# Moving first head loads and row scatters around a mixture-of-experts layer, with the weights rounded in three batches

## The diff under test

- Chunk batches 3 to 7 scatter the rows of batches 0 to 4: batch 0's first six instructions in chunk batch 3, nine instructions in batch 4, nine in batch 5, the rows of batch 3 in batch 6, those of batch 4 in batch 7. Before, they scattered the rows of batches 0 to 3, and those of batch 4 followed behind chunk batch 7.
- The gate weights are rounded and split in chunk batches 1 to 3 in parts of 1366 columns, before in batches 1 to 6 in parts of 704. The down weights are scaled at three experts a batch instead of two.
- VectorE computes the low part of quad 0 (`ff_low(0)`) ahead of the weights of chunk batch 7, and the second half of those weights and what follows them moves behind steps 0 and 1 of the feed-forward.
- The outgoing queries of head batch 0 are issued one quad later in SyncE's program, behind the loads of quad 19.
- On POOL the gather of batch 2 comes behind the first loads of heads, so that it and the gather of batch 3 follow them. The combine of batch 2 moves from steps 36 to 39 of the feed-forward into four places of the first head batch.

```diff
@@ -57,6 +57,7 @@
 N_EARLY, N_CONST = 6, 11
 
 COMBINE_STEPS = (28, 32, 35, 39, 43)
+FIRST_COMBINED = ((2, 0), (2, 1), (3, 0), (3, 1))
 COMBINED = ((8, 0), (8, 1), (9, 1), (10, 0))
 
 STEPS = G * T
@@ -101,7 +102,7 @@
         grid_at = [sum(GRID[:k]) for k in range(len(GRID) + 1)]
         over128, lower, block_no, place8 = (grid[:, grid_at[k]:grid_at[k + 1]] for k in range(4))
         wstage = sb("wstage", [P, 3 * UNITS * P])
-        W_PART = 704
+        W_BATCHES, W_PART = 3, 1366
         wh, wl = sb("wh", [P, NE, 2 * HID], F32R), sb("wl", [P, NE, 2 * HID], F32R)
         whf, wlf = (w[:, :, :].rearrange("p e h -> p (e h)") for w in (wh, wl))
         wd = sb("wd", [P, NE, HID])
@@ -367,10 +368,10 @@
                 for q in range(q0, q1):
                     if q + 2 < q1:
                         rows_in(q + 2)
+                    if f == 0 and q == q1 - 3:
+                        queries_out(0)
                     if q >= q0 + 2:
                         rows_out(q - 2)
-                    if f == 0 and q == q1 - 4:
-                        queries_out(0)
                     if f == 0 and q == q1 - 3:
                         keys_out(0)
                 rows_out(q1 - 2)
@@ -622,6 +623,10 @@
                 route_regions(i)
                 route_places(i, bank[2])
                 route_slots(i)
+
+            def ff_low(q):
+                dve.wait_ge(m["xh_ready"], q + 1)
+                dve.tensor_tensor(xl[:, q % 2, :], bank[5][:, :], xh[:, q % 2, :], ALU.subtract).then_inc(m["xl_ready"], 1)
 
             def chunks_batch(i):
 
@@ -648,9 +653,12 @@
                     input_statistics(i + 2)
                 if i >= 1:
                     chunks_out(i - 1)
+                if i == B - 1:
+                    ff_low(0)
                 chunk_weights(i, 0)
-                chunk_weights(i, 1)
-                chunks_summed(i, 0)
+                if i < B - 1:
+                    chunk_weights(i, 1)
+                    chunks_summed(i, 0)
 
             input_statistics(0)
             constants()
@@ -662,9 +670,11 @@
             def chunks_beside(s):
 
                 if s == 0:
+                    chunk_weights(B - 1, 1)
+                    chunks_summed(B - 1, 0)
+                if s == 1:
                     chunks_summed(B - 1, 1)
                     attention_columns(B - 1)
-                if s == 1:
                     route_logits(B - 2, bank[7])
                     route_top(B - 2)
                 if s == 2:
@@ -697,7 +707,7 @@
                     block_places(1)
                 if s == 14:
 
-                    dve.wait_ge(m["wl_ready"], B - 2)
+                    dve.wait_ge(m["wl_ready"], W_BATCHES)
                     dve.wait_ge(m["wd_ready"], NE)
                     dve.memset(wstage[:, 2 * UNITS * P:], 0.0).then_inc(m["zeroed"], 1)
                     dve.memset(mpad[1][:, :, :, :].rearrange("p t h c -> p (t h c)").bitcast(F32), 0.0).then_inc(m["zeroed"], 1)
@@ -706,10 +716,6 @@
                     dve.memset(va[:, :, :, HD:HD + 1], 1.0).then_inc(m["ones_ready"], 1)
 
 
-            def ff_low(q):
-                dve.wait_ge(m["xh_ready"], q + 1)
-                dve.tensor_tensor(xl[:, q % 2, :], bank[5][:, :], xh[:, q % 2, :], ALU.subtract).then_inc(m["xl_ready"], 1)
-
             def ff_product(p):
                 dve.wait_ge(m["gel_done"], p + 1)
                 two = 2 * (p % 2)
@@ -724,7 +730,8 @@
 
             def feed_forward(f, beside):
                 q0, q1, n = ff_steps(f)
-                ff_low(q0)
+                if f:
+                    ff_low(q0)
                 for s in range(n + 2):
                     if s % 2 == 0 and q0 + s // 2 + 1 < q1:
                         ff_low(q0 + s // 2 + 1)
@@ -826,6 +833,8 @@
                         finish_at(i - 1, at, prepare)
                     if prepare:
                         prepare_at(i + 1, at)
+                    if i == 0 and at in FIRST_COMBINED:
+                        combine(0, 2, FIRST_COMBINED.index(at))
                     if at in COMBINED and i <= 4:
                         combine(0, i + 3, COMBINED.index(at))
 
@@ -836,8 +845,6 @@
                     combine(0, 0)
                 if 30 <= s < 34:
                     combine(0, 1, s - 30)
-                if 36 <= s < 40:
-                    combine(0, 2, s - 36)
                 if s == 28:
                     prepare_at(0, (0, 0))
                     prepare_at(0, (0, 1))
@@ -940,10 +947,9 @@
 
                 part = slice((i - 1) * W_PART, min(i * W_PART, 2 * UNITS * P))
                 copy(whf[:, part], wstage[:, part]).then_inc(m["wh_ready"], 1)
-                if i <= NE // 2:
-                    for e in (2 * i - 2, 2 * i - 1):
-                        act_e.activation(wd[:, e, :], wstage[:, 2 * UNITS * P + e * HID:2 * UNITS * P + (e + 1) * HID], ACT.Copy,
-                                         scale=pes[:, e:e + 1]).then_inc(m["wd_ready"], 1)
+                for e in range(3 * i - 3, min(3 * i, NE)):
+                    act_e.activation(wd[:, e, :], wstage[:, 2 * UNITS * P + e * HID:2 * UNITS * P + (e + 1) * HID], ACT.Copy,
+                                     scale=pes[:, e:e + 1]).then_inc(m["wd_ready"], 1)
 
             def chunks_batch(i):
 
@@ -951,7 +957,7 @@
                 chunks_exponentials(i, 0)
                 if i + 1 < B:
                     normalised(i + 1, "in", "normed")
-                if 1 <= i < B - 1:
+                if 1 <= i <= W_BATCHES:
                     weights_rounded(i)
                 if i >= 2:
                     routed_exponentials(i - 2)
@@ -1207,13 +1213,13 @@
                                    expd[:, t, :].rearrange("p (m k) -> p m k", k=CHUNK),
                                    wgt[:, t, :].unsqueeze(2).to_broadcast([P, NC, CHUNK]), ALU.mult).then_inc(m["weighted"], 1)
 
-            SPREAD = {3: ((0, 0, 6),), 4: ((0, 6, 8), (1, 0, 4)), 5: ((1, 4, 8), (2, 0, 2)), 6: ((2, 2, 8),), 7: ((3, 0, 8),)}
+            SPREAD = {3: ((0, 0, 6),), 4: ((0, 6, 8), (1, 0, 7)), 5: ((1, 7, 8), (2, 0, 8)), 6: ((3, 0, 8),), 7: ((4, 0, 8),)}
 
             def chunks_batch(i):
 
                 for n, first, last in SPREAD.get(i, ()):
                     scatter(n, first, last)
-                if 1 <= i < B - 1:
+                if 1 <= i <= W_BATCHES:
                     weights_split(i)
                 if i + 2 < B:
                     deviation(i + 2, "in")
@@ -1243,7 +1249,6 @@
 
             for i in range(B):
                 chunks_batch(i)
-            scatter(4)
             scatter(5)
             deviation(B - 1, "ff")
             shift(B - 1, "ff")
@@ -1337,7 +1342,6 @@
 
             heads_normalised(0)
             heads_bias(0)
-            gathered(0, 2)
             split(0)
             for g in range(G - 1):
                 queries_in(0, g)
@@ -1345,6 +1349,7 @@
             queries_in(0, G - 1)
             for g in range(G - 1):
                 values_placed(0, g)
+            gathered(0, 2)
             gathered(0, 3)
             heads_batch(0, False, True)
             for i in range(1, B - 1):
@@ -1592,7 +1597,7 @@
                 p0 = 2 * q0
                 if f == 0:
 
-                    pe.wait_ge(m["wl_ready"], B - 2)
+                    pe.wait_ge(m["wl_ready"], W_BATCHES)
                     pe.wait_ge(m["wd_ready"], NE)
                     pe.wait_ge(m["consts_ready"], 1)
```

## The computation

```python
x = x + chunk_attention(layernorm(x))   # chunks of 32 rows; every chunk of queries meets all 16 chunks of keys of its batch
x = x + ffn(layernorm(x))               # the first feed-forward
x = x + head_attention(layernorm(x))    # 16 heads of width 8, softmax over 512 keys
x = x + ffn(layernorm(x))               # the same weights again

def ffn(x):                             # E = 8 experts, HID = 256, two experts per row
    logits = rms(x) * router_scale @ router_w
    combine = weights of the two largest of softmax(logits), else 0, times per_expert_scale
    gate0, gate1 = x @ gating_w[:, 0], x @ gating_w[:, 1]     # per expert
    return sum over experts of (gelu(gate0) * gate1) @ linear_w * combine
```

## Where the time went without the edit

| what | us |
|---|---|
| median of 3 runs | 995.13 |
| lowest, highest | 995.12, 996.79 |
| the profiled execution, its own time | 996.5 |
| span of the profiled execution | 994.6 |
| PE busy | 879.9 (88%) |
| DVE busy | 708.2 (71%) |
| ACT busy | 585.6 (59%) |
| POOL busy | 475.5 (48%) |

### One profiled run, no edit

How to read it: one execution, slowest core, us unless ns; L and a number is a source line. 1 busy time by engine, 2 the same in 40 slices (tenths; PEclk the granted TensorE clock), 3 DMA queues, 4 the chain that set the end, 5 groups by cost and what they waited for, 6 DMA issues and landing times.

```text
span 994.6 us, 16504 instructions
## 1 busy us (share of the span) xinstructions
PE 879.9 (88%) x4850; PEld 580.8 (58%) x4850; DVE 708.2 (71%) x1808; ACT 585.6 (59%) x1266; POOL 475.5 (48%) x615
## 2 busy tenths in 40 slices
PE   4777777599998899999999999989999999999970
PEld 2344544488887455555555555546555547888860
DVE  3799896557465778788797887877978845555642
ACT  4777655345443176766767676666776775544420
POOL 1457766753275233435565565245352322226675
PEclk9887877599999799999999999999999999999995
DMA  8988000233346424253533434225262102334552
GB/s 298 400 324 295 24 14 23 84 98 105 99 120 214 155 75 167 66 171 116 156 116 99 160 109 157 97 70 184 85 191 96 65 1 64 87 104 128 136 138 79
DMA packets 92837, 128.62 MB, mean 129 GB/s; under 512 B 10768, under 2 KB 63376, under 8 KB 88336
## 3 DMA queue, kind: packets, MB, share of 16 engines
q1 hardware_dynamic: 74480, 68.22, 21.6%
q0 software_dynamic: 17408, 58.74, 18.5%
q10 hardware_dynamic: 864, 0.60, 0.2%
HBM read 71.94 MB, written 59.77 MB: 132 GB/s over the span
## 4 chain that ended last, share of the span: by engine, by line
PE 65%; DVE 14%; POOL 7%; DMA 4%; issue 4%; ACT 3%; SPq 2%; POOLq 0%; DVEq 0%; ACTq 0%
PE banks L1633 12%; PE banks L1665 12%; PE banks L1653 10%; PE banks L1586 5%; POOL ybuf L1201 5%; DVE mpad_odd L748 3%; PE banks L1366 3%; PE banks L1561 3%; PE banks L1560 3%; PE banks L1562 3%; PE banks L1572 3%; DMA res<-in_x 2%; PE banks L1372 2%; PE banks L1725 1%; DMA ys<-yrow 1%
## 5 line engine op out<-in xcount | busy, mean ns | idle before, releaser
L1037 ACT ACTIVATE wstage<-banks 128x512 f32<-128x512 f32 x512 | 275.8, 598 | 115.6 <-PE banks L1653 113.7
L1633 PE MATMUL banks<-room 128*128 128x512 f32 x512 | 230.8, 458 | 9.0 <-DVE mpad_odd L748 5.5
L1653 PE MATMUL banks<-qpm,room 128*128 128x512 f32 x512 | 201.4, 397 | 0.6 <-ACT wstage L1037 0.6
L748 DVE TENSOR_REDUCE mpad_even<-banks 128x1 fp32r<-128x512 f32 x256 | 163.5, 685 | 45.0 <-PE banks L1633 43.1
L748 DVE TENSOR_REDUCE mpad_odd<-banks 128x1 fp32r<-128x512 f32 x256 | 163.2, 684 | 27.4 <-PE banks L1633 26.0
L1201 POOL DMA_INDIRECT ybuf<-ys,yslots x128 | 122.3, 955 | 96.4 <-DMA ys<-yrow 55.1
L1633 PEld LDWEIGHTS banks<-room 128*128 128x128 f32 x512 | 98.3, 192 | 111.7 <-DVE mpad_odd L748 52.7
L1665 PE MATMUL banks<-wstage 128*32 128x512 f32 x1024 | 137.4, 609 | 0.0
L1184 POOL DMA_INDIRECT xs<-xn_ff,slots x96 | 94.4, 983 | 61.0 <-DVE slots L475 33.5
L716 DVE TENSOR_TENSOR prod<-banks,gel 128x512 f32<-128x512 f32 x84 | 57.9, 689 | 86.8 <-ACT gel L1006 86.3
L1006 ACT ACTIVATE gel<-banks 128x512 f32<-128x512 f32 x84 | 50.3, 599 | 100.5 <-PE banks L1562 100.4
(11 more groups left out here) (177 smaller groups left out, 1397.3 us busy)
## 6 DMA issues: line engine op xcount, KB each, us to landing
room<-kd POOLq DMA_DIRECT2D x32, 1024.0 KB, 5.2
xs<-yrow SPq DMA_DIRECT2D x9, 2048.0 KB, 14.7
xin<-xs SPq DMA_DIRECT2D x168, 64.0 KB
ys<-yrow SPq DMA_DIRECT2D x42, 256.0 KB, 2.3
room<-qd POOLq DMA_DIRECT2D x32, 256.0 KB, 4.7
qd<-qh SPq DMA_DIRECT2D x16, 256.0 KB, 2.9
kd<-kh SPq DMA_DIRECT2D x16, 256.0 KB, 3.4
res<-in_x SPq DMA_DIRECT2D x8, 256.0 KB, 5.9
```

Source lines behind the costliest of these rows:

```text
L748: dve.tensor_reduce(mpad[group % 2][:, at % T, hh, ONE:ONE + 1], scored[:, :], AX.X, ALU.max, negate=True).then_inc(m["sc_max"], 1)
L1037: act_e.activation(eb[:, n % EBUFS, h * S:(h + 1) * S], bank[KEY_BANKS[key % 3]][:, :], ACT.Exp, scale=SCALE_B).then_inc(m["st_exp"], 1)
L1633: pe.matmul(bank[SCORE_BANKS[n % 3]][:, :], qp[:, g, t * P:(t + 1) * P], kp[:, hh, g, :], start=True, stop=True).then_inc(m["sc_ps"], 1)
L1653: pe.matmul(bank[KEY_BANKS[n % 3]][:, :], kp[:, hh, g, t * P:(t + 1) * P], qpm[:, g % 2, :], start=True, stop=True).then_inc(m["st_ps"], 1)
```

## Timing with the edit

The edit hardly moved the run time (-0.45%).

The kernel after the change takes 990.54 us (median of 20 runs, 985.59 to 992.12), the kernel before 995.31 us (20 runs beside them, 989.68 to 998.21). The ratio is 0.9955, with a 95% interval of 0.9939 to 0.9971: faster by 4.8 us, half of what was forecast.

The account below looks back on a forecast made before the run. Two transfers and one queue were taken to hold the matrix engine at the ends of the first feed-forward. Gains of 5.5, 4.0 and 1.0 less 1.0 us give 9.5 us: 985.6 us, between 982.8 and 989.5.

Parts of the forecast that it names:

- the first gates 5.5 us sooner: Start of the first feed-forward: earlier scatters ready quads 0 and 1, ScalarE's table load then limits; gates 5.5 us earlier.
- 4.0 us from the load of quad 19: Near the feed-forward's end: issued ahead of unready queries, this load is never late; 4.0 us with slower matmuls after the pause.
- 1.0 us from the head loads moving forward: End of the feed-forward: loads move about 11 us forward, quad 17's store still ends some 2 us late; gain 1 us.
- 1.0 us of costs: Subtracted from the gains: 0.5 us for rounding in larger parts, 0.5 us for the combine of batch 2.
- the larger roundings cost 0.5 us in batches 1 to 3: Chunk batches 1 to 3: rounding the weights in larger parts may cost 0.5 us.
- 0.5 us for the combine in the first head batch: First head batch, where maxima lead matmuls: the combine of batch 2 loads VectorE and costs 0.5 us more.
- The rival of the forecast: Chunk batches follow POOL, larger splits and scatters cost 2 us in each of six; about 998 us, chance of slower 0.03.

## Afterwards

### Why the forecast fell short

The forecast was 985.6 us, 9.5 us less than before, from four terms: the first gates 5.5 us sooner, 4.0 us from the load of quad 19, 1.0 us from the head loads moving forward, less 1.0 us of costs. The measured time was 990.54 us.

**The step that failed: the larger roundings cost 0.5 us in batches 1 to 3.** What these parts really cost is the main cause of the measured outcome: 4 to 6 us in place of 0.5, which is why a gain of 9.5 us shrank to 4.8. In the kernel before, the three larger batches alone added 6.0 us (1000.79 against 994.75 us); taken out of the kernel after, they gave about 4.3 us back (that kernel is 9.0 us below the kernel before timed beside it, the kernel after 4.8). The forecast gave no working for the 0.5 us, and it put no price of its own on splits that are 1.4 us longer. It counted POOL's slack only for the scatters of chunk batch 4. Two effects were missing.
- ScalarE rounds 1366 columns instead of 704 (1.42 us for 0.87), and in batches 1 and 2 scales three experts instead of two, ahead of things that others wait for. In batch 1 the copy of the combined columns began at 41.51 us after and 40.85 before. In batch 3 VectorE waited 1.39 us instead of 0.83 for the exponentials of the routing.
- VectorE, so delayed, meets POOL's split. In batch 3 of the kernel after, an addition of 8 columns took 3.62 us and ended when the 3.07 us split ended. The timeline of the kernel after, batch 3:

```profile
82.78 0.16 DVE L483 TENSOR_TENSOR ren<-ex 128x4 f32<-128x4 f32 x1 [1.39 <-ACT ex L902]
84.78 3.62 DVE L465 TENSOR_TENSOR seen<-seen,fresh 128x8 fp32r<-128x8 f32 x1
85.30 3.07 POOL L1248 TENSOR_TENSOR wl<-wstage,wh 128x1364 fp32r<-128x1364 f32 x1
...
88.67 2.04 PE L1450 MATMUL banks<-rows,ybuf 1*128 1x512 f32 x2 [2.59 <-DVE place L467]
...
90.64 2.08 PE L1453 MATMUL banks<-wo,ccol 128*128 128x128 f32 x8
```

PE waited 2.59 us for the places, and then took 2.08 us for eight matmuls that took 1.16 in the kernel before. That batch grew by 3.9 us, in both kernels with three parts. In a kernel that has no split in this batch and the shorter rounding, the same addition took 0.17 us.

The longer matmuls are a matter of TensorE's clock. The windows around them (length, busy us and counts of PE, PEld, DVE, ACT and POOL, granted clock, DMA share, GB/s), first of the kernel before, then of the kernel after:

```profile
80.00:82.00 2.00, 2.00 (x9) 1.67 (x9) 1.90 (x7) 0.92 (x2) 1.67 (x3) 0.50 0.08 31
82.00:84.00 2.00, 2.00 (x11) 1.24 (x11) 2.00 (x3) 2.00 (x12) 1.25 (x1) 1.00 1.85 760
```

```profile
84.00:86.00 2.00, 2.00 (x10) 1.68 (x9) 1.97 (x4) 0.76 (x2) 1.67 (x3) 0.50 1.18 477
86.00:88.00 2.00, 0.09 (x1) 0.00 (x0) 2.00 (x1) 1.88 (x10) 2.00 (x1) 0.50 0.72 279
90.00:92.00 2.00, 2.00 (x7) 1.36 (x7) 0.74 (x6) 0.24 (x1) 0.96 (x2) 0.50 0.55 217
```

In the kernel before PE worked through without a pause, and the granted clock rose from 0.50, the lower of its two levels, to 1.00. In the kernel after PE stood still for 2.59 us at that point, and the clock stayed at 0.50 until 94 us. So in this trace the batch lost time twice, in the wait and in slower matmuls behind it. That the pause kept the clock down is read from the traces and was not tested apart.

The Trainium skill, "SBUF — State Buffer", "Who interferes with whom" and "SBUF: two separate sides", says that a VectorE instruction with two inputs in SBUF contends with a GpSimd instruction that reads SBUF, and that the one that starts second waits out the whole of the other. By that rule a held instruction that reads two operands from SBUF would end with the split, and on the end the traces agree: 88.40 and 88.37 us after for `seen`, 83.28 and 83.25 before for `slots`, the instruction that writes the rows' places. On the order they do not: both are recorded as begun some 0.5 us ahead of the split that they end with, and why is open.

**The first gates 5.5 us sooner: right from the end of the chunks, smaller in the kernel.** The forecast said that the row loads would be ready in time and ScalarE's table load would set the start. From the end of the chunks to the first gates it was 9.56 us before and 3.76 after, 5.8 less. The new limit was the one named, ScalarE's table load with the high and low part behind it. With the start part alone in the kernel before (scatters a chunk batch sooner, the low part of quad 0 first) it gained 3.2 us (0.3 to 5.1 by the interval), not 5.5. In two of the three kernels that had the earlier scatters beside six splits, VectorE waited 2.4 or 2.5 us for POOL in batch 4; in the third, which has the long roundings, it did not. The forecast had seen that POOL's 2.02 us of slack would be used up, but subtracted from the new load a split that the change itself takes away, and put too little on what its removal costs in batches 1 to 3. The change buys POOL's slack in batches 4 to 6 at a price of 4 to 6 us.

**4.0 us for quad 19 and 1.0 us for the head loads: right in sum, in part by luck.** The forecast had the load of quad 19 never late, and the store of quad 17 still holding the last rows by some 2 us. With the end part alone in the kernel before (queries out behind the load of quad 19, gather and combine of batch 2 later), which took 988.44 against 994.75 us, the stretch from the rows of quad 9 to the first head maxima shrank from 67.80 to 62.71 us, 5.1 us. The wait of 3.40 us for quad 19 is gone. The store caught behind the head loads is that of quad 16 and no longer that of quad 17: it took 12.92 us and made PE wait 2.6 us, a wait that stood in no term. The whole kernel gained 6.3 us (2.4 to 8.1 by the interval), against the 5.0 of the two terms and 0.5 of cost. In the kernel after the same stretch shrank by 3.6 us only. There 16 matmuls after the wait took 3.43 us, at a granted clock of 0.69, and in the kernel with the end part alone 2.05, at 1.00.

**0.5 us for the combine in the first head batch: too small.** From the first maxima to the end, the traces of the five kernels whose end was changed are 1.1 to 1.7 us longer (665.60 to 666.26) than that of the kernel before (664.53), and those of the two others lie within 0.2 us of it. The forecast had 0.5. Whether it is the combine on VectorE or the earlier start of the heads was not separated.

So 3.2 us from the start, 6.3 from the end and 6.0 lost to the weights, each measured alone, leave 3.5 us; the change as a whole measured 4.8. The parts add within the uncertainty of the medians. The rival of the forecast, 998 us, named larger splits as the danger but priced six batches at 2 us each; the loss that the traces show for them came in chunk batches 2 and 3. Which half of the weight work costs how much over the whole kernel stays open. With only the splits short again the kernel after was 5.3 us faster than the kernel before, with only the roundings short again 6.4, and the intervals overlap.

A lower clock ahead of batch 3 does not explain the longer chunks. The window from 45 to 65 us of the kernel after:

```profile
45.00:65.00 20.00, 14.07 (x50) 8.28 (x49) 16.83 (x50) 15.34 (x49) 10.69 (x15) 0.79 1.01 374
```

and of the kernel with the end part alone, whose code up to there is that of the kernel before:

```profile
45.00:65.00 20.00, 14.18 (x53) 9.44 (x54) 16.43 (x56) 14.54 (x52) 10.47 (x17) 0.78 0.99 369
```

Both ran at a granted clock near 0.8, where the kernel before had 0.91. But the second ended its chunks at 174.70 us, 0.5 us ahead of the kernel before, and the first at 180.36. Such a difference of clock comes with the same code: the kernel before took 20.12 us for chunk batch 2, that with the end part alone 22.49.

### What to carry to other kernels

Ask of a long side job not only whether its engine has room, but what stands behind it in program order and which engine it can shut out: 1.4 us more of a subtraction on one engine and 0.6 us more of a copy on another cost 3.9 us in one batch. In this kernel six short rounds of weight work were cheaper than three long ones. Look for a short instruction with a long duration that ends together with a POOL instruction: here it was 0.17 us of work recorded as 3.62. When a change has a helper part that makes room for the main part, price the helper by itself: here it cost more than the main part of the start earned.

### What the hardware showed unexpectedly

- The loss by blocking depends on what is caught. A split of 1.68 us in batch 3 held `slots` for 2.17 us in the kernel before, and PE did not wait for it. The batch took 21.16 us, and 20.13 in the one trace with no split there, so the hold may still have cost about 1 us. A split of 1.70 us that held `seen` for 2.25 us made PE wait 1.21 us.
- A row store of 256 KB takes 2.3 us in the middle of the feed-forward (median), and 10.1 us before and 12.9 to 13.0 us after the change when it is issued beside the head loads, some 4 MB. When the loads moved forward by 9.9 us (first key load from 315.13 to 305.24 us), they caught the store of the quad before.
- A single trace of one kernel misleads on a phase: two kernels with the same code up to there ended their chunks at 172.29 and 178.01 us. Of this, 2.4 us arose in chunk batch 2, where the granted clock from 45 to 65 us was 0.91 in the one and 0.77 in the other.
